# Causal mask in the second score pass of an attention: head groups 0 and 1 masked by a GpSimd selection, groups 2 and 3 by mask matmuls

## The chip, the cores and the metric

The kernel runs on one core of one Trainium2 chip, in one launch. The metric is device time in microseconds (us) of that core; a few runs are taken and their median is compared. Engines are called PE (matrix multiply), DVE (vector), ACT (scalar and activations), POOL (GpSimd) and SP (the engine that issues most DMAs).

## The reference, cut to what matters

Four layers follow one another on 16 sequences of 256 tokens of 128 numbers: a state-space-like mix, a mixture of 9 experts with 2 chosen, a causal attention with 16 heads of 8 numbers, and a mixture of 64 experts with 8 chosen. The change lies in the attention:

```python
k = _ln((x @ Wk.T).reshape(b, t, h, s), kln_w, kln_b)
q = _ln((x @ Wq.T).reshape(b, t, h, s), qln_w, qln_b)
v = (x @ Wv.T).reshape(b, t, h, s)
dot = jnp.einsum('bqhs,bkhs->bhqk', q, k) * scalefactor
causal = jnp.triu(jnp.ones((t, t), dtype=bool), k=1)
dot = jnp.where(causal, -jnp.inf, dot)
attn = jax.nn.softmax(dot, axis=-1)
out = jnp.einsum('bhqk,bkhs->bqhs', attn, v).reshape(b, t, e)
return out @ Wu.T
```

## The kernel before, in words

The attention handles one sequence per turn. Every engine has its own program, `pe_turn`, `act_turn`, `dve_turn` and `pool_turn`, and `turns` writes them out for i = -3 to 15, one after the other: the order of an engine's instructions is the order of these calls, written by hand. An engine works strictly in that order, and a semaphore wait holds up everything behind it. Turn i mixes stages of several sequences: it attends sequence i (flag E), prepares queries, keys and row maxima of sequence i+1 (flag M), projects sequence i+2 (flag P1), normalizes sequence i+3 (flag G), and gathers expert rows for sequence i+4 (flag A, which holds for i up to 11 only).

The heads of a sequence are taken in four groups g of four heads. A first pass, `scores_q(g)`, makes scores with the query on the partitions, and DVE takes the negated maximum of every row of them (`maxima(g)`). A second pass, `scores_k(g)`, makes the scores again with the key on the partitions and the maximum already subtracted; ACT takes their exponential into the tile `pt` (`exp(g)`, two instructions, L871 for banks 0 and 1 and L873 for bank 2), and `values(g)` multiplies it with the values (L1858 and L1864). A 256 by 256 score matrix is causal, so it is kept as three blocks of 128 by 128 for each head: the two on the diagonal need a mask, the third is full. The mask is added in PSUM by matmuls of an identity matrix with a constant tile `msk` that holds -1e30 in the upper triangle: in `scores_k(g)` L1810 (256 columns, twice) and L1817 (512 columns, once), in `scores_q(g)` L1834 and L1839.

PE's order in a turn is: `turned` of keys and queries (L1794, spread into layouts by matmuls), `scores_k(0)`, the projection `qkv(0)`, `scores_q(0)`, `scores_k(1)`, `qkv(1)`, `values(0)`, `scores_q(1)`, `with_maxima(1)` (L1794), `values(1)`, `scores_k(2)`, and so on to `values(3)` and the output projection. `scores_q(0)` waits for the copy `qT` of ACT (L916). `values(g)` waits for the exponentials through the semaphore `c_P`. ACT's order in the same stretch is: copies of the keys, `qT`, `exp(0)`, a copy of `qkv(0)` (L889), small normalization steps, `exp(1)`, the copy of `qkv(1)`, squares, and later the reciprocal deviations `rq` (L940).

POOL's order in a turn is: `gather(i+4)` (four indirect DMAs, L637, only where A holds), `p2_pool` (copy of the values into `vp`, L679), `parts(i)` (splits a chunk of the last layer's expert weights into a high part, L686, and a low part, L689), `p1_pool(i+2)` (scales queries and keys, L654, L658, L660, after waiting for `rq`), and `p1_low(i+2)` (low parts of keys and queries, L672; the one for the queries waits for ACT's copies `qs`, L896).

Of the kernel before, what the change touches and what calls it, by code (L numbers as in the profile page):

```python
# [16 lines left out]
ALU = mybir.AluOpType  # L17
ACT = mybir.ActivationFunctionType
AX = mybir.AxisListType
ds = bass.ds  # L20

P = 128
# [4 lines left out]
def apart(eng, passed):  # L27

    eng.sem_inc(passed, 1)
# [23 lines left out]
def bass_two_layers(nc, x, W1, b1, W2, b2, W3, b3, Wr, Wg, Wu, Wd, WkT, WqT, WvT, WuT, kln_w, kln_b, qln_w, qln_b,  # L53
# [23 lines left out]
    with ExitStack() as ctx:  # L77
# [3 lines left out]
        def sem(name):  # L81
            return ctx.enter_context(nc.semaphore(name))

        ps = ctx.enter_context(nc.psum_tensor("ps", [P, 8, 512], F32))
        bank = [ps[:, i, :] for i in range(8)]
# [56 lines left out]
        base = sb1("base", [P, E1], F32)  # L142
# [40 lines left out]
        WC = 512  # L183
# [14 lines left out]
        wh = high("wh", [P, E2 * F2 + NP2 * D], F32R)  # L198
        wl = high("wl", [P, E2 * F2 + NP2 * D], F32R)
        wst = high("wst", [P, 2, WC], F32)  # L200
# [7 lines left out]
        def sb2(name, shape, dt):  # L208
# [3 lines left out]
        H = 16  # L212
        S = D // H
# [7 lines left out]
        lnw = sb2("lnw", [P, 2, H, S], F32)  # L221
# [9 lines left out]
        zs = sb2("zs", [P, 2, 2, 3 * D], F32)  # L231
        kz = sb2("kz", [P, 2, 4, 4, 2 * P], F32R)
        wuT = sb2("wuT", [P, D], F32)
        vp = sb2("vp", [P, 2, 2, H, S + 1], F32)
        identb = sb2("identb", [P, P], BF16)
        mskf = sb2("mskf", [P, 2, P], F32)
        msk = sb2("msk", [P, 2, 4, P], BF16)
# [7 lines left out]
        rq = sb2("rq", [P, 2, 2 * H], F32)  # L245
        nq = sb2("nq", [P, 2, 2, 2 * D], F32)
        qT = sb2("qT", [P, 4, 2 * P], F32R)
        q2T = sb2("q2T", [P, 4, 2 * P], F32R)
# [3 lines left out]
        pt = sb2("pt", [P, 2, 3, 4, P], F32)  # L252
# [39 lines left out]
        dve_passed, pool_passed = sem("dve_passed"), sem("pool_passed")  # L292
# [28 lines left out]
        c_in, c_const, c_w = sem("c_in"), sem("c_const"), sem("c_w")  # L321
        act_c, dve_c1, dve_cf = sem("act_c"), sem("dve_c1"), sem("dve_cf")
        xo_r = sem("rows_copied")
        c_mv, c_rs, c_xn, c_xT, c_xh, c_xl, c_z, c_zs, c_cen, c_sq, c_vs, c_rq, c_n, c_wb, c_nh, c_lo, c_dup, c_vp = (
            sem(n) for n in ("ln3_stats", "ln3_rstd", "ln3_out", "ln3_T", "ln3_T_hi", "ln3_T_lo", "qkv", "qkv_copied",
                             "qk_centred", "qk_squares", "qk_vars", "qk_rstd", "qk_scaled", "qk_affine", "qk_hi", "qk_lo",
                             "qk_spread", "v_spread"))
        c_T, c_qT, c_kT, c_S1, c_mx, c_nm, c_T2, c_q2, c_S2, c_P, c_PV, c_OT, c_F1, c_F2, c_F3, c_F4, c_F5, c_F6 = (
            sem(n) for n in ("qk_T", "q_T_copied", "k_T_copied", "scores_q", "row_max", "max_spread", "q2_T", "q2_T_copied",
# [13 lines left out]
        c_q2d, c_kz, c_T3 = sem("q2_T_copied_dve"), sem("k_T_spread"), sem("k_T")  # L343
        act_own2, dve_own2 = sem("act_own2"), sem("dve_own2")
        k_first = sem("first_k_rows")
        dve_ln = sem("dve_ln")
        pool_w, act_c2, dve_nm = sem("pool_w"), sem("act_c2"), sem("dve_nm")
        u_hlp = sem("e_hl_pool")
        rows_out = sem("weight_rows_out")
        rows_in = [sem("weight_rows_in0"), sem("weight_rows_in1")]  # L350
        pool_h, u_sg0 = sem("pool_h"), sem("e_silu_shared")

        def rounds(turn):

# [50 lines left out]
        def wait_q2(eng, b, c):  # L405

            eng.wait_ge(c_q2 if c else c_q2d, b + 1)
# [9 lines left out]
        def heads4(v, c):  # L417
            return v[:, :, c * D:(c + 1) * D].rearrange("p u (h s) -> p u h s", h=H)

        def over_both(w, c):  # L420
            return w[:, c, :, :].rearrange("p h s -> p (h s)").unsqueeze(1).broadcast_to([P, 2, D])
# [128 lines left out]
        def _(pool):  # L550
# [7 lines left out]
            for dst, pattern, cm, b0 in ((rev9[:, :, :], [[0, RT], [-1, E1]], 0, E1), (off9[:, :], [[REG, E1]], 0, 0),  # L558
# [6 lines left out]
                                        base=0, pattern=[[-1, P]], channel_multiplier=1))  # L565

            own.done(pool.affine_select(out=trif[:, :], in_=trif[:, :], compare_op=ALU.is_gt, fill=0.0,
                                        base=0, pattern=[[1, P]], channel_multiplier=-1))
# [74 lines left out]
            gather(1, 1)  # L643


            def p1_pool(b, p):

                pool.wait_ge(c_rq, b + 1)
                if b == 0:
                    for made in (c_n, pool_w, c_wb):  # L650
                        pool.sem_inc(made, 1)
                for n, c in ((2, 0),) if b == 0 else ((1, 1), (2, 0)):
                    cols = slice(c * D, (c + 1) * D)
                    pool.tensor_tensor(heads4(nq[:, 0, :, :], c), heads4(zs[:, p, :, :], c),  # L654
                                       rq[:, :, c * H:(c + 1) * H].unsqueeze(3).broadcast_to([P, 2, H, S]),
                                       op=ALU.mult).then_inc(c_n, 1)
                    pool.wait_ge(c_n, b * 2 + n)
                    pool.tensor_tensor(nq[:, 1, :, cols], nq[:, 0, :, cols], over_both(lnw, c), op=ALU.mult).then_inc(pool_w, 1)  # L658
                    pool.wait_ge(pool_w, b * 2 + n)
                    pool.tensor_tensor(nq[:, 0, :, cols], nq[:, 1, :, cols], over_both(lnb, c), op=ALU.add).then_inc(c_wb, 1)  # L660

            def p1_low(b, p):
# [19 lines left out]
            def parts(c, p, loads):  # L682

                pool.wait_ge(w_in[p], loads)
                apart(pool, pool_passed)
                pool.tensor_copy(wh[:, ds(c * WC, WC)], wst[:, p, :]).then_inc(pool_h, 1)  # L686
                pool.wait_ge(pool_h, c + 1)
                apart(pool, pool_passed)
                pool.tensor_tensor(wl[:, ds(c * WC, WC)], wst[:, p, :], wh[:, ds(c * WC, WC)].bitcast(F32),  # L689
                                   op=ALU.subtract).then_inc(wd_done, 1)  # L690
# [10 lines left out]
            def expert_rows():  # L701
# [5 lines left out]
                apart(pool, pool_passed)  # L707
                pool.tensor_copy(selr[:, :, :], idp[:, :].unsqueeze(2).broadcast_to([P, EP, F2])).then_inc(d_const, 1)

            def pool_turn(i, half, p, E, F, M, P1, G, A):  # L710
                if isinstance(i, int) and i == -3:
                    return
                if A:
                    gather(i + 4, p)
                if M:
                    p2_pool(i + 1, 1 - p)
                if E:
                    parts(i, p, (half + 1) * (16 * WC // D))
                if P1:
                    p1_pool(i + 2, p)  # L720
                    p1_low(i + 2, p)
                if i == B - 2:
                    shared_parts()
                if i == B - 1:
                    expert_rows()
# [925 lines left out]
        def _(pe):  # L1651
# [134 lines left out]
            def pe_turn(i, half, p, E, F, M, P1, G, A):  # L1786
# [12 lines left out]
                def scores_k(g):  # L1799

                    if E:
                        if g > 0 or i > 0:
                            pe.wait_ge(c_P, (i * 4 + g) * 2 - 1)
                        else:
                            pe.wait_ge(c_mx, 4)
                        if g % 2 == 0:
                            wait_q2(pe, i, g // 2)
                        for c in range(2):
                            o = bank[c].rearrange("p (j k) -> p j k", j=2)
                            pe.matmul(o[:, :, 0:P], identb[:, :], msk[:, 1, 0:2, :], start=True, stop=False,  # L1810
                                      skip_group_check=True)
                            for j in range(2):
                                pe.matmul(o[:, j, :], kz[:, p, g, 2 * c + j, 0:P], q2T[:, g, :], start=False, stop=True,
                                          skip_group_check=True)
                        if g > 0 or i > 0:
                            pe.wait_ge(c_P, (i * 4 + g) * 2)
                        pe.matmul(bank[2], identb[:, :], msk[:, 1, :, :], start=True, stop=False, skip_group_check=True)  # L1817
                        for j in range(4):
                            ins = pe.matmul(bank[2][:, j * P:(j + 1) * P], kz[:, p, g, j, P:2 * P], q2T[:, g, P:2 * P],  # L1819
                                            start=False, stop=True, skip_group_check=True)  # L1820
                        ins.then_inc(c_S2, 1)

                def scores_q(g):
# [21 lines left out]
                def values(g):  # L1845

                    if E:
                        pe.wait_ge(c_P, (i * 4 + g) * 2 + 1)
                        if g == 0:
                            pe.wait_ge(c_vp, i + 1)  # L1850
                            if M:
                                pe.wait_ge(c_qT, b1 + 1)
                            else:
                                pe.wait_ge(c_OT, i * 4)
                        else:
                            pe.wait_ge(c_OT, i * 4 + g)
                        for j in range(4):
                            pe.matmul(bank[6][j * HW:j * HW + S + 1, 0:2 * P], vp[:, p, 0, 4 * g + j, :],  # L1858
                                      pt[:, g % 2, j // 2, j % 2 * 2:j % 2 * 2 + 2, :].rearrange("p a k -> p (a k)"),
                                      start=True, stop=False, skip_group_check=True)  # L1860
                        pe.wait_ge(c_P, (i * 4 + g) * 2 + 2)
                        for j in range(4):
                            o = bank[6][j * HW:j * HW + S + 1, 0:2 * P]
                            ins = pe.matmul(o[:, P:2 * P], vp[:, p, 1, 4 * g + j, :], pt[:, g % 2, 2, j, :],  # L1864
                                            start=False, stop=True, skip_group_check=True)
                        ins.then_inc(c_PV, 1)
# [240 lines left out]
```

## Time and profile before

| what | value |
|---|---|
| median of three runs | 1157.89 us (1150.02, 1157.89 and 1159.80) |
| the profiled execution's own time | 1155.29 us |
| its span, first to last instruction | 1153.5 us |
| mean granted PE clock over the span | 0.927 of full speed |
| PE busy, share of the span | 985.6 us, 85% |
| DVE, ACT, POOL busy | 835.7 us, 719.7 us, 448.2 us |
| attention of sequences 0 to 15, from the first `values` to the last | about 366 to 678 us of the span |

The profiled execution is one run, and all durations below come from it. Its own time is 1.8 us above its span, and 2.6 us below the median. An engine's busy time is the sum of what its instructions took, without overlaps; matmuls are pipelined and their ends are modelled, so the distance from one start to the next says more than the duration of one. In a timeline each row is: start, duration, engine, line, operation, output from inputs, shapes, how many, and in brackets how long the engine sat idle before it and who ended that.

### The profile page before, as it was taken

Reading aid. Unit: us, or ns where it says so; the run is one execution under the profiler, and the core shown is the slowest. Engines: PE = TensorE matmul, PEld = TensorE weight load, DVE = VectorE, ACT = ScalarE, POOL = GpSimd, SP = SyncE. Lnnn points to the kernel's source line nnn. Section 1 sums busy time; section 2 is a strip of 40 time slices with the busy share of each in tenths; the row PEclk is TensorE's granted clock in tenths of the full one; section 3 lists DMA queues with packets and bytes.
Section 4 is the critical chain, followed back from the end, with each engine's and each line's share of the span. In section 5 each row is a group of like instructions: output and inputs, shape, how many; then the busy total and the mean of one; then the engine's idle time right before and its main releaser. Section 6 shows DMA issues by size and latency. Waiting matters only on the chain.

```text
span 1153.5 us, 20662 instructions
## 1 busy us (share of the span) xinstructions
PE 985.6 (85%) x6131; PEld 783.9 (68%) x6164; DVE 835.7 (72%) x1959; ACT 719.7 (62%) x1400; POOL 448.2 (39%) x506
## 2 busy tenths in 40 slices
PE   2564149999928999999999979989999999999998
PEld 1453149999925677777676757777777777777776
DVE  2788727777649787878877667878786878786865
ACT  1444025555436777877777657777776677776865
POOL 0077780000056555655552403333333333333333
PEclk9666569999959999999999989999999999999999
DMA  7101112222121010110100014141414040405040
GB/s 222 29 37 44 66 56 63 63 63 65 53 55 27 24 33 20 29 29 26 31 20 19 1 34 92 35 98 35 99 31 103 16 118 16 116 14 119 15 119 10
DMA packets 60511, 61.85 MB, mean 54 GB/s; under 512 B 16480, under 2 KB 54784, under 8 KB 58368
## 3 DMA queue, kind: packets, MB, share of 16 engines
q1 hardware_dynamic: 56320, 52.27, 18.2%
q0 software_dynamic: 4096, 8.40, 2.3%
q8 instruction: 49, 0.80, 0.3%
q14 instruction: 46, 0.38, 0.1%
HBM read 45.90 MB, written 14.75 MB: 53 GB/s over the span
## 4 chain that ended last, share of the span: by engine, by line
PE 51%; DMA 11%; ACT 8%; DVE 8%; issue 7%; POOL 4%; SPq 1%; DVEq 0%; POOLq 0%; ACTq 0%
DMA cwB<-cwd 8%; PE ps L1794 3%; PE ps L1858 3%; POOL xs L582 3%; PE ps L2017 3%; PE ps L1841 2%; PE ps L1739 2%; PE ps L1740 2%; PE ps L2019 2%; PE ps L2018 2%; PE ps L1995 2%; PE ps L1997 2%; PE ps L1996 2%; DMA cwd<-cwS 2%; PE ps L1819 2%
## 5 line engine op out<-in xcount | busy, mean ns | idle before, releaser
L733 POOL TENSOR_TENSOR hl<-h,hh 128x512 fp32r<-128x512 f32 x128 | 165.6, 1294 | 317.7 <-ACT hh L986 317.7
L986 ACT ACTIVATE hh<-h 128x512 fp32r<-128x512 f32 (+1 forms) x264 | 165.1, 625 | 31.3 <-DVE h L1597 30.1
L1496 DVE TENSOR_REDUCE nm<-ps 128x4 f32<-128x512 f32 (+1 forms) x128 | 116.3, 951 | 41.5 <-PE ps L1841 41.0
L1597 DVE TENSOR_TENSOR h<-sg,ps 128x512 f32<-128x512 f32 x160 | 108.3, 677 | 38.6 <-ACT sg L974 37.3
L637 POOL DMA_INDIRECT yg<-ys,gps x64 | 62.4, 975 | 176.9 <-issue 166.4
L974 ACT ACTIVATE sg<-ps 128x512 f32<-128x512 f32 x160 | 95.7, 598 | 52.1 <-PE ps L1997 51.8
L2017 PE MATMUL ps<-hh,wh 128*128 128x512 f32 x256 | 105.0, 410 | 23.4 <-DVE hl L1604 22.2
L1597 DVE TENSOR_TENSOR h<-ps,cwB 128x512 f32<-128x512 f32 x96 | 65.7, 685 | 61.5 <-ACT ps L974 39.5
L1995 PE MATMUL ps<-xh,wh 128*128 128x512 f32 x256 | 106.4, 416 | 0.0
L582 POOL DMA_INDIRECT xs<-xo,posi x64 | 72.4, 1131 | 78.6 <-DVE posi L1143 60.0
L1996 PE MATMUL ps<-xl,wh 128*128 128x512 f32 x256 | 102.8, 402 | 0.0
L1997 PE MATMUL ps<-xh,wl 128*128 128x512 f32 x256 | 102.5, 400 | 0.0
L2019 PE MATMUL ps<-hh,wl 128*128 128x512 f32 x256 | 102.4, 400 | 0.0
L1604 DVE TENSOR_TENSOR hl<-h,hh 128x512 fp32r<-128x512 f32 (+1 forms) x136 | 92.9, 683 | 12.9 <-ACT hh L986 12.8
L2018 PE MATMUL ps<-hl,wh 128*128 128x512 f32 x256 | 102.1, 399 | 0.0
L2017 PEld LDWEIGHTS ps<-hh,wh 128*128 128x128 f32 x256 | 48.6, 190 | 47.7 <-DVE hl L1604 33.3
L974 ACT ACTIVATE ps<-ps 128x512 f32<-128x512 f32 x96 | 56.0, 583 | 35.4 <-PE ps L1997 35.2
L871 ACT ACTIVATE pt<-ps 128x1024 f32<-128x1024 f32 x64 | 65.4, 1023 | 15.2 <-PE ps L1819 14.3
L1296 DVE TENSOR_TENSOR hb<-sg,ps 128x352 f32<-128x352 f32 x72 | 37.5, 521 | 44.3 <-ACT sg L807 44.3
L2004 PE MATMUL ps<-cwT,selr 128*128 128x512 f32 x160 | 65.0, 406 | 0.0
L807 ACT ACTIVATE sg<-ps 128x352 f32<-128x352 f32 x72 | 33.5, 466 | 49.5 <-PE ps L1722 49.5
L1739 PE MATMUL ps<-wd,hh 128*128 (+1 forms) x216 | 60.8, 310 | 1.2 <-DVE yb L1310 1.2
(322 smaller groups left out, 2720.3 us busy)
## 6 DMA issues: line engine op xcount, KB each, us to landing
cwB<-cwd SPq DMA_DIRECT2D x32, 768.0 KB
xb<-xs SPq DMA_DIRECT2D x72, 64.0 KB, 1.8
ys<-yb SPq DMA_DIRECT2D x72, 64.0 KB, 1.6
cwd<-cwS SPq DMA_DIRECT2D x8, 384.0 KB
x_res<-in_L_attn_x_dram SPq DMA_DIRECT2D x4, 512.0 KB, 6.5
wst<-in_L_ffn_W_up_dram SPq DMA_DIRECT2D x32, 64.0 KB, 2.2
wst<-in_L_ffn_W_down_dram SPq DMA_DIRECT2D x32, 64.0 KB, 1.9
out_dram<-y SPq DMA_DIRECT2D x8, 256.0 KB, 11.6
```

The costliest lines, as they stand in the source:

```text
L582: pool.indirect_dma_start(out=xs, out_offset=bass.IndirectOffsetOnAxis(ap=posi[:, r % 2, j, c:c + 1], axis=0), in_=xo[:, r % 2, j, :], in_ ...
L733: pool.tensor_tensor(hl4[:, u % 3, :], h4[:, u % 3, :], hh4[:, u % 3, :].bitcast(F32), op=ALU.subtract).then_inc(u_hlp, 1)
L974: act.activation(to, bank[u % 3][r, :], ACT.Silu).then_inc(u_sg, 1)
L986: act.activation(hh4[r, u % 3, :], h4[r, u % 3, :], ACT.Copy).then_inc(u_hh, 1)
L1496: ins = dve.tensor_reduce(nm[:, u, 4 * g:4 * g + 4], o, axis=AX.X, op=ALU.max, negate=True)
L1597: dve.tensor_tensor(h4[:, u % 3, :], first, second, op=ALU.mult).then_inc(u_h, 1)
L1995: pe.matmul(o, hi, xh4[:, p, :], start=True, stop=False)
L1996: pe.matmul(o, hi, xl4[:, p, :], start=False, stop=False)
L1997: pe.matmul(o, lo, xh4[:, p, :], start=False, stop=True).then_inc(u_up, 1)
L2017: pe.matmul(o, hi, hh4[r, u % 3, :], start=u == 0, stop=False)
L2018: pe.matmul(o, hi, hl4[r, u % 3, :], start=False, stop=False)
L2019: ins = pe.matmul(o, lo, hh4[r, u % 3, :], start=False, stop=u == NU - 1)
```

## The change

For head groups 0 and 1 the mask matmuls of `scores_k` are left out. The exponentials of the upper triangle then come out as whatever they are, and POOL zeroes them afterwards in the tile `pt` with two selections for each group (`affine_select`, 128 x 512 each: the diagonal block of the first 128 keys, and that of the last 128). `values(0)` and `values(1)` wait for these selections, through a new semaphore `c_tri`, in place of the exponentials. On POOL the selections of both groups stand behind `p2_pool` and ahead of `parts`. Groups 2 and 3 keep their mask matmuls, and the first pass `scores_q` keeps its own for all groups. Two semaphores that POOL used for its own links are merged into one.

```diff
@@ gpsimd
+            def causal(i, g):
+
+                pool.wait_ge(c_P, (i * 4 + g) * 2 + 2)
+                apart(pool, pool_passed)
+                for o in (pt[:, g % 2, 0:2, 0:4:2, :].rearrange("p b j k -> p (b j) k"), pt[:, g % 2, 2, :, :]):
+                    ins = pool.affine_select(out=o, in_=o, compare_op=ALU.is_ge, fill=0.0, base=0,
+                                             pattern=[[0, 4], [1, P]], channel_multiplier=-1)
+                ins.then_inc(c_tri, 1)
...
                 if M:
                     p2_pool(i + 1, 1 - p)
                 if E:
+                    causal(i, 0)
+                    causal(i, 1)
                     parts(i, p, (half + 1) * (16 * WC // D))
@@ tensor, scores_k
+                        masked = g >= 2
                         for c in range(2):
                             o = bank[c].rearrange("p (j k) -> p j k", j=2)
-                            pe.matmul(o[:, :, 0:P], identb[:, :], msk[:, 1, 0:2, :], start=True, stop=False,
-                                      skip_group_check=True)
+                            if masked:
+                                pe.matmul(o[:, :, 0:P], identb[:, :], msk[:, 1, 0:2, :], start=True, stop=False,
+                                          skip_group_check=True)
...
-                        pe.matmul(bank[2], identb[:, :], msk[:, 1, :, :], start=True, stop=False, skip_group_check=True)
+                        if masked:
+                            pe.matmul(bank[2], identb[:, :], msk[:, 1, :, :], start=True, stop=False, skip_group_check=True)
@@ tensor, values
-                        pe.wait_ge(c_P, (i * 4 + g) * 2 + 1)
+                        if g < 2:
+                            pe.wait_ge(c_tri, i * 2 + g + 1)
+                        else:
+                            pe.wait_ge(c_P, (i * 4 + g) * 2 + 1)
@@ gpsimd, p1_pool and parts: the same instructions, linked through one semaphore
-                pool.tensor_copy(wh[:, ds(c * WC, WC)], wst[:, p, :]).then_inc(pool_h, 1)
-                pool.wait_ge(pool_h, c + 1)
+                pool_links.link(pool.tensor_copy(wh[:, ds(c * WC, WC)], wst[:, p, :]))
```

## Rows read from the trace of the kernel before

**Rows 1.** Busy time of each engine in one stretch; then granted PE clock, DMA share, GB/s.

```profile
548.50:569.00 20.50, 20.04 (x178) 14.62 (x179) 16.46 (x34) 15.78 (x32) 12.08 (x18) 1.00 0.10 26
```

**Rows 2.** Waits of PE in turns 8 to 11: total us, times, longest us.

```profile
PE ps L1834 <- ACT qT L916: 1.5, 4, 0.4
```

**Rows 3.** Timeline of PE in turn 9, from scores_q(0) to values(1).

```profile
545.84 0.39 PE L1834 MATMUL ps<-msk,identb 128*128 128x512 bf16 x1 [0.37 <-ACT qT L916]
...
547.02 0.28 PE L1810 MATMUL ps<-msk,identb 128*128 128x256 bf16 x1
...
547.73 0.39 PE L1817 MATMUL ps<-msk,identb 128*128 128x512 bf16 x1
...
549.02 0.62 PE L1858 MATMUL ps<-pt,vp 128*9 128x256 f32 x8
...
549.79 0.39 PE L1834 MATMUL ps<-msk,identb 128*128 128x512 bf16 x1
...
550.26 0.28 PE L1839 MATMUL ps<-msk,identb 128*128 128x256 bf16 x1
...
550.97 0.64 PE L1794 MATMUL ps<-idr,qs 128*128 128x256 f32 x4
551.54 0.62 PE L1858 MATMUL ps<-pt,vp 128*9 128x256 f32 x8
```

**Rows 4.** Timeline of POOL in turn 9.

```profile
541.37 0.79 POOL L672 TENSOR_TENSOR qs<-nq,qs 128x256 fp32r<-128x256 f32 x1 [3.11 <-ACT qs L896]
...
547.90 0.41 POOL L679 COPY vp<-zs 128x256 f32<-128x256 f32 x1
548.25 0.62 POOL L686 CAST wh<-wst 128x512 fp32r<-128x512 f32 x1
549.05 1.28 POOL L689 TENSOR_TENSOR wl<-wst,wh 128x512 fp32r<-128x512 f32 x1 [0.18 <-POOL wh L686]
553.43 0.63 POOL L654 TENSOR_TENSOR nq<-zs,rq 128x256 f32<-128x256 f32 x1 [3.10 <-ACT rq L940]
```

**Rows 5.** Timeline of ACT in turn 9.

```profile
546.59 0.60 ACT L873 ACTIVATE pt<-ps 128x512 f32<-128x512 f32 x1
...
549.47 0.59 ACT L873 ACTIVATE pt<-ps 128x512 f32<-128x512 f32 x1
549.95 0.50 ACT L889 ACTIVATE zs<-ps 128x384 f32<-128x384 f32 x1
...
553.10 0.26 ACT L940 ACTIVATE rq<-rql 128x64 f32<-128x64 f32 x1
```

**Rows 6.** POOL groups before 440 us: shapes, count, busy us, mean ns, idle us.

```profile
L598 POOL MEMSET mskf<- 128x256 f32 x1 | 0.3, 318 | 0.0
...
L613 POOL TENSOR_SCALAR_AFFINE_SELECT mskf<-mskf 128x128 f32<-128x128 f32 x1 | 0.3, 300 | 0.0
L606 POOL CAST idr<-ident 128x128 fp32r<-128x128 f32 x1 | 0.3, 298 | 0.0
...
L554 POOL MEMSET eps_c<- 128x1 f32 x1 | 0.1, 100 | 0.0
```

**Rows 7.** Timeline of POOL: the copy into vp in turns 0 and 11.

```profile
365.24 0.40 POOL L679 COPY vp<-zs 128x256 f32<-128x256 f32 x1
...
588.72 0.41 POOL L679 COPY vp<-zs 128x256 f32<-128x256 f32 x1
```

**Rows 8.** Timeline of PE: start of values(0) in turns 0 and 11.

```profile
366.36 0.62 PE L1858 MATMUL ps<-pt,vp 128*9 128x256 f32 x8
...
589.86 0.62 PE L1858 MATMUL ps<-pt,vp 128*9 128x256 f32 x8
```

**Rows 9.** Timeline of POOL in turn 12, the first turn without a gather.

```profile
603.34 0.40 POOL L679 COPY vp<-zs 128x256 f32<-128x256 f32 x1
```

**Rows 10.** Timelines of ACT and PE in turn 15: end of exp(0), start of values(0).

```profile
665.01 0.59 ACT L873 ACTIVATE pt<-ps 128x512 f32<-128x512 f32 x1
...
666.59 0.62 PE L1858 MATMUL ps<-pt,vp 128*9 128x256 f32 x8
```

More of the change, by code:

```diff
@@ L323, in bass_two_layers @@
         xo_r = sem("rows_copied")
-        c_mv, c_rs, c_xn, c_xT, c_xh, c_xl, c_z, c_zs, c_cen, c_sq, c_vs, c_rq, c_n, c_wb, c_nh, c_lo, c_dup, c_vp = (
+        c_mv, c_rs, c_xn, c_xT, c_xh, c_xl, c_z, c_zs, c_cen, c_sq, c_vs, c_rq, c_wb, c_nh, c_lo, c_dup, c_vp = (
             sem(n) for n in ("ln3_stats", "ln3_rstd", "ln3_out", "ln3_T", "ln3_T_hi", "ln3_T_lo", "qkv", "qkv_copied",
-                             "qk_centred", "qk_squares", "qk_vars", "qk_rstd", "qk_scaled", "qk_affine", "qk_hi", "qk_lo",
+                             "qk_centred", "qk_squares", "qk_vars", "qk_rstd", "qk_affine", "qk_hi", "qk_lo",
                              "qk_spread", "v_spread"))
@@ L345, in bass_two_layers @@
         k_first = sem("first_k_rows")
+        c_tri = sem("probs_causal")
         dve_ln = sem("dve_ln")
-        pool_w, act_c2, dve_nm = sem("pool_w"), sem("act_c2"), sem("dve_nm")
+        pool_w, act_c2, dve_nm = sem("pool_links"), sem("act_c2"), sem("dve_nm")
         u_hlp = sem("e_hl_pool")
@@ L350, in bass_two_layers @@
         rows_in = [sem("weight_rows_in0"), sem("weight_rows_in1")]
-        pool_h, u_sg0 = sem("pool_h"), sem("e_silu_shared")
+        u_sg0 = sem("e_silu_shared")
         def rounds(turn):
@@ L643, in _ @@
             gather(1, 1)
+            pool_links = Tickets(pool, pool_w)
             def p1_pool(b, p):
@@ L649, in p1_pool @@
                 if b == 0:
-                    for made in (c_n, pool_w, c_wb):
-                        pool.sem_inc(made, 1)
+                    pool.sem_inc(c_wb, 1)
                 for n, c in ((2, 0),) if b == 0 else ((1, 1), (2, 0)):
                     cols = slice(c * D, (c + 1) * D)
[L654 to L659, printed above, removed]
+                    pool_links.link(pool.tensor_tensor(
+                        heads4(nq[:, 0, :, :], c), heads4(zs[:, p, :, :], c),
+                        rq[:, :, c * H:(c + 1) * H].unsqueeze(3).broadcast_to([P, 2, H, S]), op=ALU.mult))
+                    pool_links.link(pool.tensor_tensor(nq[:, 1, :, cols], nq[:, 0, :, cols], over_both(lnw, c), op=ALU.mult))
                     pool.tensor_tensor(nq[:, 0, :, cols], nq[:, 1, :, cols], over_both(lnb, c), op=ALU.add).then_inc(c_wb, 1)
@@ L1807, in scores_k @@
                             wait_q2(pe, i, g // 2)
+                        masked = g >= 2
                         for c in range(2):
                             o = bank[c].rearrange("p (j k) -> p j k", j=2)
-                            pe.matmul(o[:, :, 0:P], identb[:, :], msk[:, 1, 0:2, :], start=True, stop=False,
-                                      skip_group_check=True)
+                            if masked:
+                                pe.matmul(o[:, :, 0:P], identb[:, :], msk[:, 1, 0:2, :], start=True, stop=False,
+                                          skip_group_check=True)
                             for j in range(2):
-                                pe.matmul(o[:, j, :], kz[:, p, g, 2 * c + j, 0:P], q2T[:, g, :], start=False, stop=True,
-                                          skip_group_check=True)
+                                pe.matmul(o[:, j, :], kz[:, p, g, 2 * c + j, 0:P], q2T[:, g, :], start=not masked and j == 0,
+                                          stop=True, skip_group_check=True)
                         if g > 0 or i > 0:
                             pe.wait_ge(c_P, (i * 4 + g) * 2)
-                        pe.matmul(bank[2], identb[:, :], msk[:, 1, :, :], start=True, stop=False, skip_group_check=True)
+                        if masked:
+                            pe.matmul(bank[2], identb[:, :], msk[:, 1, :, :], start=True, stop=False, skip_group_check=True)
                         for j in range(4):
                             ins = pe.matmul(bank[2][:, j * P:(j + 1) * P], kz[:, p, g, j, P:2 * P], q2T[:, g, P:2 * P],
-                                            start=False, stop=True, skip_group_check=True)
+                                            start=not masked and j == 0, stop=True, skip_group_check=True)
                         ins.then_inc(c_S2, 1)
```

## The prediction, made before the changed kernel was run

> **What bounds the kernel now.** I looked first at the busy times by stretch, to see which engine fills the attention's turns. One turn takes 20.4 us, and PE is busy for 20.04 of 20.50 us, at a granted clock of 1.00, that is 2.4 GHz [rows 1]. ACT and DVE have about four us of room, POOL eight. So PE looks like the bound, and matmuls taken from it look like time gained. A busy share is an average, though, and the next view, PE's own waits, says where it is not PE that decides: over four turns PE has one single wait, four times 0.37 us, in front of `scores_q(0)`, for ACT's copy `qT` [rows 2, 3]. Everywhere else it runs from one instruction into the next. The third view is the timelines of PE, ACT and POOL around `values(0)` and `values(1)`, since these are what the change makes wait.
>
> **What is removed from PE.** For each of groups 0 and 1 two matmuls of 256 columns and one of 512 go, 1024 columns. In `scores_q(1)` the mask of 512 columns together with its 512 real columns takes from 549.79 to 550.26, 0.47 us [rows 3]; so 1024 columns are worth up to 0.47 us for a group, 0.94 us a turn and 15 us in 16 turns. The lower bound is near 0, where loading the weights of the real matmuls, and not the columns, sets the pace. I take 0.47, the nearest row; it turns out below that it hardly enters the sum.
>
> Group 0's share is worth nothing: `scores_k(0)` comes ahead of `scores_q(0)`, which waits for `qT` whether PE gets there early or not [rows 2]. The idle 0.37 us just grow to 0.84. Group 1's share lies behind this wait: `scores_k(1)` starts at 547.02 as before, and PE would reach `values(0)` at 548.55 instead of 549.02 [rows 3].
>
> ACT gains nothing directly. It has no idle time from the copies of the keys to the second copy of the projection: `exp(1)` ends at 550.06 because of what ACT does before it, and the copy of `qkv(1)` starts at 549.95 [rows 5].
>
> **What is added on POOL, and when it can start.** POOL's turn begins when ACT has the queries' copy ready (541.37), goes through four indirect DMAs, and reaches the copy into `vp` at 547.90; the next instruction starts at 548.25 [rows 4]. `exp(0)` is over by 547.19 [rows 5]. So the selections of group 0 wait for POOL, not for ACT: they take the place of the cast that stands at 548.25.
>
> The price of a selection of 128 x 512 is not in the trace. One of 128 x 128 takes 300 ns, a cast of the same shape 298 ns [rows 6], and the cast of 128 x 512 takes 0.62 us [rows 4]. I take 0.61 us, because at the one size that both show they are alike. Bounds: 0.52 us from below, the 256-column memset (318 ns) carried to 512 columns by its slope over the memset of one column (100 ns) [rows 6]; 1.28 us from above, the two-input operation of this shape [rows 4]. Instructions that follow each other without a wait start 0.06 us before the one ahead ends (547.90 + 0.41 against 548.25). For PE to see the end of the second one I allow 0.1 us; PE followed the end of `qT` by about as much, and POOL's own next step by 0.18 [rows 4].
>
> Let s be the time of one selection. `values(0)` may start at 548.25 + (s - 0.06) + s + 0.1 = 548.29 + 2s. With s = 0.61 that is 549.51, against 549.02 before: 0.49 us late. PE waits there with `scores_q(1)`, `with_maxima(1)`, `values(1)` and `scores_k(2)` queued behind, so ACT's `exp(2)` waits as well.
>
> **Does the delay get lost again?** From `values(0)` to the end of the turn PE has no wait [rows 2], and everything ACT, DVE and POOL then wait for comes from PE. The delay therefore goes right through to ACT's copy `qs`, which opens POOL's next turn. This closes a loop: `qs`, gather, `vp`, two selections, `values(0)`, PE to `values(3)`, `qs`. In it none of the removed matmuls lies: groups 0 and 1 are scored before `values(0)`, on the other branch. So the loop's length is the old turn plus 2s - 0.73, however much PE saves.
>
> Group 1: `exp(1)` ends at 550.06, POOL is free at about 549.4, so these selections end near 551.3 and PE sees them at 551.4; `values(1)` comes at 551.54 + 0.49. Hidden. `parts` moves from 548.25 to about 551.3 and ends near 553.4; behind it `p1_pool` waits for `rq`, which ends at 553.36 and now at 553.85 [rows 4, 5]. Hidden too, with 0.4 us to spare; were this cover gone, the delay would first eat the 3.11 us that POOL idles later in the turn, ahead of the queries' low part [rows 4]. The weights' loads on SP's queue wait for `parts`, 3 us later in a turn of 20; a chunk has two turns' time with two buffers. The merged semaphores change no wait.
>
> **The sum.** Turns 0 to 11 have a gather. Between `vp` starting and `values(0)` there lie 1.12 us in turn 0 and in turn 9, and 1.14 in turn 11 (first, ninth and last of twelve) [rows 3, 4, 7, 8]: 12 x 0.49 = 5.9 us. In turns 12 and 13 there is no gather, `vp` is copied seven us earlier [rows 9], and the selections follow the exponentials: with turn 9's times 547.19 + 0.07 + 1.16 + 0.1 = 548.52, so `values(0)` comes at 548.55, a gain; but `values(1)` needs group 1's selections at 550.06 + 1.33 = 551.39 against 551.54, and 0.15 us a turn is left: -0.3. Turn 14 comes to about 0. In turn 15 ACT is late: `exp(0)` ends at 665.60, the selections are seen at 666.93, against 666.59 [rows 10]; group 1 likewise, and 0.5 us goes on into the router of the next layer. Together 5.9 - 0.3 + 0.5 = 6.1 us. The profiled execution's own time is 1155.3, so 1161.4 us; against the median of 1157.9 shown, the same 6.1 us would make 1164.0. I keep 1161.4 and let the range hold the other.
>
> **Rivals.** *A slow selection.* If most of the 300 ns of the 128-column selection grow with the columns, and only the 100 ns of a one-column memset are fixed [rows 6], 512 columns take 0.10 + 4 x 0.20 = 0.90 us. Then `values(0)` is 2 x 0.90 - 0.73 = 1.07 us late: 12.8 us in twelve turns, and in turns 12 to 15, where `values(1)` now waits 0.4 to 1.1 us, another 2.6: 15 us, 1170.7. At 1.28 us it would be 12 x 1.83 plus about 6, 28 us and 1183. For it: only one size of selection is in the trace. Against it: the equal time of the cast.
>
> The Trainium skill bears on this rival: GPSIMD Engine Reference, section 7 (Performance pitfalls for Q7 kernels), gives 2.03 cycles an element for a body that compares and selects, and 1.03 where it is unrolled by two. By the first, at the page's 1.2 GHz, 512 elements would be an estimated 0.87 us without the fixed part, and the sum near this rival's; the row of 300 ns speaks rather for the second.
>
> *PE's saving arrives.* PE is the busiest engine. If the selections were seen before PE is ready, at 548.55, each turn would lose group 1's 0.47 us: 16 x 0.47 = 7.5 us, 1147.8. It decides at POOL's `vp` copy, which ends at 548.31: two selections would have to fit in 0.15 us, or the gather to end 1 us sooner. Both sides of the `qT` wait together, 15 us and 1140, would need ACT to be quicker as well.
>
> *Hidden after all.* PE's ends are modelled, and some slack behind `values(0)` may not show. If it is 0.5 us a turn, the time stays at 1155.
>
> **How the numbers follow.** The forecast (s between 0.52 and 0.75, 4 to 9 us more) has 0.65, the slow selection 0.23, PE's saving 0.06, hidden 0.06. A change of 1%, 11.6 us, is about what a measurement of this kernel can tell from none. The forecast, the hidden case and most of PE's saving lie within it; slower than that is the slow selection, and a little of the forecast's upper end; faster would need both groups' matmuls to count, 0.03. The range takes the hidden case at its low end, with 2 us for the runs' scatter, and the slow selection up to s = 1.0; what is beyond, 0.15, stays out.
>
> **What would show it.** Right: PE's waits get a second entry, `values(0)` for POOL's selection in `pt`, about 1 us in each of twelve turns (0.47 saved and 0.49 late), and the one for `qT` grows to 0.8; a turn lasts 20.9 us with a gather; a selection takes about 0.61 us. Wrong: selections near 0.9 us, a turn of 20.0 us, or turns that stay at 20.4 although `values(0)` is late.

## The result and the profile after

The changed kernel takes 1159.73 us (median of 26 runs, 1156.25 to 1165.79), the kernel before 1153.26 us over 26 runs of the same session. The ratio is 1.0064, with a 95% interval from 1.0048 to 1.0079: 0.64% slower, 7.4 us; the two medians lie 6.5 us apart. The forecast was 6.1 us more. Its absolute 1161.4 us lies 1.7 us too high, since it was added to the profiled execution's 1155.3 us, 2.0 us above this median.

The price of a selection comes from the groups of POOL in the attention (shapes, count, busy us, mean ns, idle):

```profile
L714 POOL TENSOR_SCALAR_AFFINE_SELECT pt<-pt 128x512 f32<-128x512 f32 x64 | 39.0, 633 | 35.2 <-ACT pt L883 35.2
```

PE's waits in turns 8 to 11 of the changed kernel, which answer to [rows 2]:

```profile
PE ps L1874 <- POOL pt L714: 4.1, 4, 1.4
PE ps L1848 <- ACT qT L926: 3.5, 4, 0.9
```

POOL's timeline in turn 9, which answers to [rows 4]:

```profile
544.43 0.78 POOL L672 TENSOR_TENSOR qs<-nq,qs 128x256 fp32r<-128x256 f32 x1 [3.10 <-ACT qs L906]
...
550.96 0.41 POOL L679 COPY vp<-zs 128x256 f32<-128x256 f32 x1
551.32 1.21 POOL L714 TENSOR_SCALAR_AFFINE_SELECT pt<-pt 128x512 f32<-128x512 f32 x2
553.11 1.22 POOL L714 TENSOR_SCALAR_AFFINE_SELECT pt<-pt 128x512 f32<-128x512 f32 x2 [0.58 <-ACT pt L883]
554.28 0.61 POOL L686 CAST wh<-wst 128x512 fp32r<-128x512 f32 x1
...
556.99 0.63 POOL L656 TENSOR_TENSOR nq<-zs,rq 128x256 f32<-128x256 f32 x1 [0.64 <-ACT rq L950]
```

And PE's in the same stretch, down to `values(0)` of turn 10, which answers to [rows 3]:

```profile
548.94 0.58 PE L1848 MATMUL ps<-kz,qT 128*128 128x512 f32 x1 [0.88 <-ACT qT L926]
...
550.08 0.64 PE L1825 MATMUL ps<-q2T,kz 128*128 128x256 f32 x4
...
550.95 0.39 PE L1904 MATMUL ps<-wqh,xch 128*128 128x384 f32 x1
...
552.59 0.62 PE L1874 MATMUL ps<-pt,vp 128*9 128x256 f32 x8 [0.89 <-POOL pt L714]
...
573.50 0.62 PE L1874 MATMUL ps<-pt,vp 128*9 128x256 f32 x8 [0.90 <-POOL pt L714]
```

The reader is to see four things. `scores_k(1)` without masks takes 550.08 to 550.95, 0.87 us against 1.33 before (547.02 to 548.35). PE then stands still for 0.89 us until POOL's second selection is over. POOL goes from the copy into `vp` straight into group 0's selections, without a wait: it is POOL that is late there, not ACT. And group 1's selections come after a wait for ACT (0.58 us), so POOL has time to spare at that point. From 552.59 to 573.50 a turn takes 20.91 us, against 20.41 before.

The last turn shows something else. First DVE, POOL and PE of the kernel before, from turn 15 into the next layer, then of the changed one; the rows that begin with two times are stretches of the windows view (busy time of each engine, then granted clock, DMA share, GB/s):

```profile
672.30 0.43 DVE L1404 TENSOR_TENSOR bi<-af,ebi 128x256 f32<-128x256 f32 x1
...
661.01 2.32 POOL L708 CAST selr<-idp 128x2560 fp32r<-128x2560 f32 x1 [10.96 <-PE ps L1841]
...
674.01 0.66 PE L1877 MATMUL ps<-ident,ot 128*128 128x128 f32 x4 [1.00 <-DVE oo L1486]
...
682.61 0.66 PE L1995 MATMUL ps<-xh,shh 128*64 128x512 f32 x1 [0.80 <-ACT cwS L858]
...
697.38 0.38 PE L2063 MATMUL ps<-ident,oo 128*128 128x128 f32 x2
...
682.61:688.61 6.00, 6.00 (x16) 4.53 (x17) 1.74 (x4) 3.47 (x6) 0.00 (x0) 0.50 0.40 87
```

```profile
676.56 1.50 DVE L1414 TENSOR_TENSOR bi<-af,ebi 128x256 f32<-128x256 f32 x1
...
675.47 2.32 POOL L707 CAST selr<-idp 128x2560 fp32r<-128x2560 f32 x1 [0.26 <-POOL idp L702]
...
670.64 0.62 PE L1874 MATMUL ps<-pt,vp 128*9 128x256 f32 x8 [0.73 <-POOL pt L714]
...
679.35 0.66 PE L1893 MATMUL ps<-ident,ot 128*128 128x128 f32 x4 [2.07 <-DVE oo L1496]
...
688.41 0.66 PE L2011 MATMUL ps<-xh,shh 128*64 128x512 f32 x1 [0.39 <-ACT cwS L868]
...
701.24 0.38 PE L2079 MATMUL ps<-ident,oo 128*128 128x128 f32 x2
...
679.00:686.00 7.00, 4.95 (x33) 3.18 (x33) 6.51 (x27) 2.04 (x4) 0.00 (x0) 0.57 0.00 1
...
688.41:694.41 6.00, 6.00 (x23) 4.19 (x24) 2.94 (x7) 4.96 (x8) 0.89 (x1) 0.85 0.42 91
```

POOL's large cast of the selector rows (a constant tile for the next layer) ran from 661.01 to 663.33 before, ahead of `values(0)` of turn 15 and nine us ahead of the router's sum on DVE. Behind the last selections it now runs from 675.47 to 677.79, and DVE's sum of the router's bias, which starts in the middle of it, takes 1.50 us instead of 0.43. PE waits 2.07 us for what follows on DVE instead of 1.00, and in the seven us from 679 on its granted clock is 0.57, which is mostly the lower of the two levels, 1.2 GHz. Before, it was still near the upper one in that part of the turn (0.99 from 674 to 682). From `values(0)` of turn 15 to the first matmul of the next layer the changed kernel takes 17.77 us, the kernel before 16.02.

These 1.75 us are not lost for good, though. In the kernel before, the clock falls right behind: it is 0.50 over the first six us of the next layer, where the changed kernel has 0.85. At PE's last transposes of attention results (L2063 and L2079, 13 to 15 us into the layer) the kernel before is 697.38 - 666.59 = 30.79 us behind its `values(0)` of turn 15, the changed one 701.24 - 670.64 = 30.60 us. The stretch of low clock has changed its place, and what it cost ahead of the layer is gone again there. Each of the two is one execution.

From the copy into `vp` of turn 0 to these transposes, the kernel before takes 697.38 - 365.24 = 332.14 us, the changed one 701.24 - 363.40 = 337.84 us: 5.70 us more. By the starts of `values(0)` from turn to turn this divides into 5.9 us for the twelve turns with a gather, 0.5 us for one gather, in turn 8, that ran late and that was hidden before, -0.5 us for turns 12 to 14, and -0.2 us for turn 15 and the start of the next layer. The two spans, 1158.7 and 1153.5 us, are 5.2 us apart; the remaining -0.5 us lies ahead of the attention and farther behind it, where the change does nothing.

### The profile page after: what moved, and what is told of

Its sections match the earlier page's. It is cut to its first block, busy times and chain, and to the rows that moved or that the text cites. A ratio compares the mean times of both kernels' runs of the same rounds, so it can differ in the third digit from the quotient of the medians.

```text
span 1158.7 us, 20565 instructions
## 1 busy us (share of the span) xinstructions
PE 973.6 (84%) x6036; PEld 776.7 (67%) x6068; DVE 826.5 (71%) x1959; ACT 717.8 (62%) x1400; POOL 488.0 (42%) x570
## 4 chain that ended last, share of the span: by engine, by line
PE 49%; POOL 12%; DMA 12%; issue 10%; DVE 8%; ACT 6%; SPq 1%; DVEq 0%; POOLq 0%; ACTq 0%
DMA cwB<-cwd 8%; POOL xs L583 6%; POOL yg L638 3%; PE ps L1874 3%; PE ps L2033 3%; PE ps L2034 2%; PE ps L2035 2%; PE ps L2011 2%; PE ps L2013 2%; PE ps L2012 2%; PE ps L1749 2%; PE ps L1750 2%; PE ps L1730 2%; PE ps L1731 2%; PE ps L1732 2%
```

## The experiments

Two theories stood against each other: that the loop through POOL sets a turn ("loop"), and that PE's columns set it and the stall is something beside. All ratios are to the kernel before, on the same chip.

**e1: what PE saves, alone.** Selections out, masks of groups 0 and 1 out.

```diff
-                    causal(i, 0)
-                    causal(i, 1)
...
-                        if g < 2:
-                            pe.wait_ge(c_tri, i * 2 + g + 1)
-                        else:
-                            pe.wait_ge(c_P, (i * 4 + g) * 2 + 1)
+                        pe.wait_ge(c_P, (i * 4 + g) * 2 + 1)
```

> Mask matmuls of groups 0 and 1 left out as in the change, and the selections left out too, so that these two groups see keys of the future; values(0) and values(1) wait for the exponentials again. It shows what PE's saving is worth alone. Theory 'loop' (in turns with a gather POOL's way from the gather through the two selections to values(0) sets the turn, and PE's saving lies outside it): no wait of PE for POOL, the wait for qT near 0.85 us, values(0) 0.47 us earlier, but scores_q(1) held by DVE's maxima, so 0.25 to 0.4 us a turn are gained: 4 to 6.5 us less than before, ratio 0.9945 to 0.9965. Rival 'PE's columns set the turn' (both groups' 0.94 us count): 15 us less, ratio 0.987.

Measured: 0.9970 (0.9953 to 0.9988), 3.5 us less; a turn lasts 20.13 us, 0.28 less than before. PE's waits over four of its turns:

```profile
PE ps L1846 <- ACT qT L924: 3.5, 4, 0.9
PE ps L1845 <- DVE nm L1504: 0.3, 1, 0.3
```

Of 0.94 us a turn that PE no longer works, 0.47 go into the wait for `qT` (0.9 instead of 0.4), nearly 0.2 into the wait for DVE's maxima ahead of `scores_q(1)`, and 0.28 arrive. The rival's 15 us are out.

**e2: the selections without PE's saving.** All masks kept.

```diff
-                        masked = g >= 2
+                        masked = True
```

> The selections and their wait as in the change, but all mask matmuls kept, so PE saves nothing. Theory 'loop': turns with a gather last 20.9 us as in the changed kernel, since the removed matmuls were never in the loop; PE waits for POOL 0.55 us in each of them instead of 1.03; only the gain of turns 12 and 13 goes: 0.5 us more than the changed kernel, ratio to before about 1.007. Rival 'PE's columns set the turn, and the selections cost more than the masks': 15 us more than the changed kernel, turns of 21.8 us, ratio 1.019.

Measured: 1.0077 (1.0056 to 1.0098), 20.91 us a turn with a gather, the changed kernel's own. PE's waits over four turns:

```profile
PE ps L1874 <- POOL pt L714: 2.2, 4, 0.9
PE ps L1847 <- ACT qT L926: 1.5, 4, 0.4
```

This separates the theories best: 1024 columns for each of two groups go back onto PE in every turn, and the turn does not grow. What PE saves in the changed kernel turns into waiting, 0.47 us at `qT` and 0.47 at `values(0)`.

**e3 and e10: a longer way through POOL.** Group 0's selections done again, both (e3) or one (e10).

```diff
+                halves = (pt[:, g % 2, 0:2, 0:4:2, :].rearrange("p b j k -> p (b j) k"), pt[:, g % 2, 2, :, :])
...
+                if g == 0:
+                    pool_links.link(ins)
+                    for o in halves:
+                        ins = pool.affine_select(out=o, in_=o, compare_op=ALU.is_ge, fill=0.0, base=0,
+                                                 pattern=[[0, 4], [1, P]], channel_multiplier=-1)
                 ins.then_inc(c_tri, 1)
```

> The changed kernel with group 0's two selections done a second time (same result). Theory 'loop': each turn with a gather grows by two more selections, 2 x 0.58 us and one link of about 0.15, so 1.3 us: turns of 22.2 us, 12 x 1.3 = 16 us, and some 3 us more in turns 12 to 15: 19 us more than the changed kernel, ratio to before 1.023. Rival 'part of the delay is hidden behind values(0)': clearly under 1 us a turn, ratio under 1.015.

Measured: 1.041 (1.0383 to 1.0437), turns of 23.7 us, 2.8 more instead of 1.3. `values(0)` itself comes 1.3 us later behind `vp` (2.95 us instead of 1.63), as expected; the rest arises behind it. PE in turn 9, and two windows (most of turn 9, and the 22.3 us behind it, most of turn 10):

```profile
577.35 0.62 PE L1880 MATMUL ps<-pt,vp 128*9 128x256 f32 x8 [2.22 <-POOL pt L720]
...
578.58 0.31 PE L1858 MATMUL ps<-msk,identb 128*128 128x256 bf16 x1
...
579.12 0.44 PE L1858 MATMUL ps<-msk,identb 128*128 128x256 bf16 x1
...
584.42 0.28 PE L1858 MATMUL ps<-msk,identb 128*128 128x256 bf16 x1
```

```profile
574.00:598.00 24.00, 20.80 (x176) 14.95 (x176) 16.02 (x36) 15.95 (x33) 15.86 (x24) 0.93 0.09 24
598.00:620.30 22.30, 19.09 (x173) 14.01 (x174) 15.83 (x34) 15.81 (x32) 15.65 (x24) 1.00 0.09 25
```

After the wait the same mask matmul goes from 0.28 to 0.44 us and back: the clock has fallen for a few us. In turn 10 it stayed up, and the turn lasted 22.23 us, the expected 1.3 more, although the wait ahead of it was the same 2.2 us. e10 was made to test this with a shorter wait.

> The changed kernel with one more selection of group 0 (the second one done again, same result), after e3_group0_twice had grown by 2.8 us a turn where 1.3 were expected, with PE's clock down behind a wait of 2.2 to 2.7 us. Theory 'loop, and a clock that falls only behind long waits': PE's wait for POOL grows from 1.03 to 1.7 us, the clock stays at 2.4 GHz or nearly so, turns with a gather last 21.55 us, 0.65 more: 8 us more than the changed kernel, ratio to before 1.0135. Rival 'each further selection costs more than its own time by itself': half of what the two of e3 cost, 1.4 us a turn, turns of 22.3 us, ratio 1.023.

Measured: 1.0181 (1.0140 to 1.0221); a turn with a gather 21.66 us, 0.75 more than the changed kernel, with PE's waits for POOL at 1.6 us in an ordinary turn and a granted clock of 1.00:

```profile
PE ps L1880 <- POOL pt L720: 3.3, 2, 1.6
...
365.00:600.00 235.00, 206.05 (x1846) 150.46 (x1869) 171.30 (x355) 171.52 (x336) 162.65 (x239) 1.00 0.10 25
```

So a selection costs its own time, and nothing of it is hidden. The ratio came out higher than 1.0135 because turns 12 to 14 grew by 0.6 to 0.7 us each as well, which that expectation had left out.

**e4: group 1 alone.**

```diff
-                    causal(i, 0)
                     causal(i, 1)
...
-                        masked = g >= 2
+                        masked = g != 1
...
-                        if g < 2:
-                            pe.wait_ge(c_tri, i * 2 + g + 1)
+                        if g == 1:
+                            pe.wait_ge(c_tri, i + 1)
```

> Only group 1 is masked by selections; group 0 keeps its mask matmuls and values(0) waits for the exponentials. Theory 'loop': POOL is free long before exp(1) ends, so values(0) never waits for POOL, values(1) is reached by its selections just in time, and group 1's saving arrives in part, 0.15 to 0.35 us a turn: 2.5 to 5.5 us less than before, ratio 0.995 to 0.998. Rival 'selections beside other work cost time by themselves' (by contention with DVE, or by what POOL does later): half of what the change cost, 3 to 4 us more than before, ratio 1.003.

Measured: 1.0001 (0.9982 to 1.0020), neither the one nor the other, though its turns last 20.13 us, as short as without selections. The last turn takes most of the gain away. From `values(0)` of turn 0 to that of turn 15 the trace has 296.74 us, 3.5 less than before; then come 18.47 us to the next layer, against 16.02, with the DVE sum at 1.39 us beside the cast again, and at the transposes in the next layer 1.4 us of this loss is left (32.20 us behind `values(0)` of turn 15, against 30.79). There the trace is still 2 us ahead of the kernel before, more than the times show. The experiment had kept the changed kernel's order on POOL in the last turn.

**e5: another order on POOL.** The copy into `vp` and three gathers ahead of group 0's selections, the fourth between the two groups.

```diff
-                if A:
+                if A and E:
+                    gather_list(i + 4, p)
+                elif A:
                     gather(i + 4, p)
                 if M:
                     p2_pool(i + 1, 1 - p)
+                if A and E:
...
+                    gather_rows(p, range(3))
                 if E:
                     causal(i, 0)
+                    if A:
+                        gather_rows(p, range(3, 4))
                     causal(i, 1)
```

> The changed kernel with another order on POOL in turns with a gather: the list of rows, the copy into vp, three of the four gathers, the selections of group 0, the fourth gather, the selections of group 1; nothing added or left out. Theory 'loop': POOL is free at about the time at which exp(0) ends, the selections are seen 1.3 us after that, just when PE is ready; PE's wait for POOL at values(0) falls from 1.03 us to under 0.2, turns last 20.1 to 20.2 us as without selections, and only the last turn keeps its loss of nearly 2 us: 2 to 3 us less than before, ratio 0.997 to 0.9985. Rival 'the selections themselves are too much for POOL or its port': p1_pool or the rows of the fourth gather come late in place of values(0), turns stay above 20.4 us, ratio over 1.002.

Measured: 0.9978 (0.9965 to 0.9991), turns of 20.13 us. Nothing is left out here, and all four groups are masked as in the changed kernel. POOL in one turn:

```profile
536.57 0.39 POOL L689 COPY vp<-zs 128x256 f32<-128x256 f32 x1
...
540.03 0.96 POOL L642 DMA_INDIRECT yg<-ys,gps  x1 [0.30 <-issue]
541.70 1.22 POOL L724 TENSOR_SCALAR_AFFINE_SELECT pt<-pt 128x512 f32<-128x512 f32 x2 [0.72 <-ACT pt L901]
543.08 0.95 POOL L642 DMA_INDIRECT yg<-ys,gps  x1
544.40 1.22 POOL L724 TENSOR_SCALAR_AFFINE_SELECT pt<-pt 128x512 f32<-128x512 f32 x2 [0.37 <-ACT pt L901]
```

POOL now waits for ACT ahead of group 0's selections (0.72 us), and PE's list of waits no longer has POOL in it. The selections do the same work beside the same DVE instructions; only their place was the loss.

**e6, e7, e8: the last turn's order put back.** In the last turn `parts` and the selector rows stand ahead of the selections, in the changed kernel (e6), with e5's order (e7), and with group 1 alone (e8).

```diff
+                if i == B - 1:
+                    parts(i, p, (half + 1) * (16 * WC // D))
+                    expert_rows()
                 if E:
                     causal(i, 0)
                     causal(i, 1)
+                if E and i < B - 1:
                     parts(i, p, (half + 1) * (16 * WC // D))
...
-                if i == B - 1:
-                    expert_rows()
```

> The changed kernel with only the last turn's order on POOL put back: the last chunk of weights and the selector rows (the cast to 128 x 2560) ahead of the last selections. Theory 'port': the sum of the router's bias on DVE, 1.50 us there while that cast runs on POOL and 0.43 before, goes back to 0.43, PE's long wait for DVE in the last turn goes from 2.1 to about 1.1 us and PE's clock stays up longer: 1.2 to 2 us less than the changed kernel, ratio to before 1.005. Rival: the 1.50 us are chance or come from the selections, and the ratio stays at 1.0065.

Measured: 1.0071 (1.0049 to 1.0093), no gain that the times show. In the trace the last turn is 1.4 us shorter up to the next layer, 16.38 us against 17.77; DVE's sum is back at 0.42 us, and PE's wait at 1.00:

```profile
677.10 0.42 DVE L1416 TENSOR_TENSOR bi<-af,ebi 128x256 f32<-128x256 f32 x1
...
678.81 0.66 PE L1895 MATMUL ps<-ident,ot 128*128 128x128 f32 x4 [1.00 <-DVE oo L1498]
...
702.18 0.38 PE L2081 MATMUL ps<-ident,oo 128*128 128x128 f32 x2
...
687.41:693.41 6.00, 6.00 (x16) 4.53 (x17) 1.74 (x4) 3.47 (x6) 0.00 (x0) 0.50 0.36 72
```

The low clock then falls into the first six us of the next layer, as in the kernel before (0.50, last row), and the transposes there come 31.15 us behind `values(0)` of turn 15, against 30.60 in the changed kernel. The order mends the slow sum, but by this trace it gains nothing farther on.

> Both orders of e5_gather_split and e6_rows_early together. Theory 'loop' and 'port': they add up, 0.28 us a turn in 14 turns and nothing lost in the last: 4 to 5 us less than before, ratio 0.996. Rival: as in the two alone, ratio over 1.0.

Measured: 0.9975 (0.9955 to 0.9995), not clear of e5's 0.9978; 0.996 was expected, which the interval still holds. Its turns last 20.13 us. In the profiled run the last turn took 17.84 us although DVE's sum was at 0.43; there PE's clock was already down when the turn began (0.76 over the first seven us from `values(0)` on).

> Only group 1 by selections, as in e4_group1_only, with the last turn's order put back as in e6_rows_early. Theory 'port': the 2 us that the last turn lost there come back: turns of 20.14 us as there, ratio 0.998 in place of 1.0001. Rival: no change against e4_group1_only.

Measured: 0.9955 (0.9939 to 0.9971), 5.2 us less than before, where e4 without this order had 1.0001 and 0.998 was expected. The last turn takes 17.06 us instead of 18.47, and at the transposes the two traces are 1.9 us apart (30.33 and 32.20 us behind `values(0)` of turn 15); what makes up the rest of some 5 us between e4 and e8 is not shown. Of all versions tried, this one has the lowest ratio.

**e9: group 1 alone, without the last two turns.**

```diff
-                    causal(i, 1)
+                    if i < B - 2:
+                        causal(i, 1)
```

> Group 1 by selections in turns 0 to 13 only, turns 14 and 15 with all mask matmuls as before, and the last turn's order on POOL put back. The last turns have no projection beside them, and there values(1) waited 1.1 us for its selections. Theory 'loop': turns 0 to 13 last 20.13 us as in e8_group1_early, turns 14 and 15 are those of before, 1 us less than e8_group1_early: about 5 us less than before, ratio 0.9945 to 0.996. Rival: the wait in the last turn was cover for something later (the router on DVE), and the ratio is that of e8_group1_early, 0.9955, or more.

Measured: 0.9981 (0.9959 to 1.0002), where 0.9945 to 0.996 was expected, and not told apart from e8. From `values(0)` of turn 0 to the next layer the trace gains 0.2 us against e8, with 16.48 us in the last turn, but that lies far within the scatter.

## Why the prediction was right, and the step that missed

*The loop* was right, and its terms too: `values(0)` starts 1.63 us behind `vp`, forecast 548.29 + 2 x 0.61 - 547.90 = 1.61; a turn with a gather lasts 20.91 us, forecast 20.9; PE's waits are 0.9 us for POOL in an ordinary turn and 0.9 for `qT`, forecast about 1 and 0.8. e2 shows that PE's saving lies outside the loop, e5 that the loop opens when the gather leaves it, e10 that what is added to it comes out whole.

*The price of a selection* was 0.633 us, forecast 0.61, so the slow selection falls away. From 300 ns at 128 columns [rows 6] to 633 at 512 it is 0.87 ns a column. The Trainium skill's page GPSIMD Engine Reference, section 7 (Performance pitfalls for Q7 kernels), has 1.03 or 2.03 cycles an element for a compare and select. At the page's 1.2 GHz these 0.87 ns are an estimated 1.04 cycles, which agrees with its unrolled case. The forecast's lower bound was mis-worked: the memset rows carried to 512 columns give 0.54 us, not 0.52; nothing hangs on it.

*Turns 12 to 14* gave back 0.5 us, forecast 0.3. The copy into `vp` comes 5.8 us earlier there than with a gather, not seven (6.9 us ahead of `values(0)` instead of 1.1), which changes nothing in that step. *PE's saving arrives* fell as a rival by e2; e1 bounds what it could have brought at 3.5 us, not 7.5, since DVE's maxima were not in that rival's price.

*Turn 15 is the step that missed.* Forecast: the selections late behind ACT, and 0.5 us that go on into the router. Measured in the trace: 1.75 us at the first matmul of the next layer, most of it not from the selections, and -0.2 us at the transposes 13 us farther on. The prediction moved `parts` behind the selections and asked what waits for it, but not what stands behind `parts` in the last turn: the selector rows' cast, which went from an empty stretch into the middle of DVE's router. The traces of the changed kernel, e2, e4, e5 and e10 show the sum at 1.38 to 1.50 us beside the cast, those of e6 to e9 at 0.42 or 0.43 without it; in e3, which has the changed kernel's order but a cast that was over 2.2 us ahead of the sum, it took 0.42. What a slower DVE instruction then cost PE, and PE's clock, is read from the traces; that part was not tried alone. Nor did the prediction ask where the low clock that follows lies before and after, on which it hangs whether such a loss stays.

The late gather's 0.5 us was not in the sum either. So it is partly luck that the sum came out near the result: the 0.5 us of the gather that it left out stand against 0.7 us too much for turn 15 and 0.2 us too little taken off for turns 12 to 14, so that the trace has 5.7 us where 6.1 were forecast.

What stays open: the interval of e6 reaches from 1.0049 to 1.0093 and holds both the expected 1.005 and no gain at all, and the last turns were compared by one trace of each kernel. e7 did not show that the gains of e5 and of the last turn's order add up.

## What to carry to other kernels

An engine that is busy 98% of a turn can still be off the path that sets it: follow the turn from an event back to itself, through every engine's queue, and see whether the removed work lies on that circle. Work given to an idle engine costs by its place in that engine's queue, so ask what stands ahead of it when its input is ready; here three quarters of the gather ahead and one quarter behind turned a loss of 0.64% into a gain of 0.22%. And follow what is pushed back to the end of the last turn, where its neighbours are others than in the turns before, and follow it far enough to see whether a loss there stays.

## What the hardware showed that was not expected

A wait of PE can cost more than its length. With waits of 1.6 us in ordinary turns, and one of 2.1, the granted clock stayed at 1.00 (e10). In e3 turns 1 to 9 began `values(0)` with a wait of 2.2 us, one of them with 2.7; their clock was 0.93, and an ordinary one lasted 1.5 us longer than turn 10, which had 1.00 behind the same wait of 2.2 us. So the length of that wait alone does not decide it; what does is not shown. The prediction had priced waits at their length alone.

A DVE sum with two inputs in SBUF took 1.38 to 1.50 us instead of 0.43 when it met POOL's cast of 128 x 2560, and ended 0.3 us after it. The copy just ahead of it on DVE, from PSUM and with one input, took 0.42 us beside the same cast, as before. The Trainium skill's GPSIMD Engine Reference, section 8 (Key points), names two SBUF inputs as a case in which the two engines contend for their common interface; the traces of e4 and of the changed kernel agree.
